# The gate's softmax and mix moved into its first loop by quarters, and a triangular solve with VectorE's part in PSUM

### Which function is being tuned?

```python
M = where(strict_lower, kb @ k.T, 0)              # chunks of 32 tokens, 512 of them over batch and heads
T = solve_triangular(eye + M, eye, lower=True, unit_diagonal=True)
...
h1 = gelu(concat([hidden, stats]) @ mlp1_w.T + mlp1_b)
logits = h1 @ mlp2_w.T + mlp2_b                   # 4 per token and head
p = softmax(logits / softplus(logit_temp), -1)
p = maximum(p, 0.02)
p = p / sum(p, -1)
o = p0 * local_short + p1 * local_long + p2 * delta_out + p3 * v_direct
o = o + sigmoid(conv_res_logit) * local_short
o = o * rsqrt(mean(o * o, -1) + eps) * norm_w     # then @ o_w.T
```

### What was edited?

In the solve VectorE's three chunks live in six PSUM banks; GpSimd's chunk stays in SBUF. Every four rows are copied to SBUF, and TensorE turns them while the substitution goes on. The low half is now formed by TensorE, which subtracts the stored high half in PSUM; ScalarE stores both halves.

```diff
+        minus_ident = sb("minus_ident16", [P, P], F16)
+        whole = ctx.enter_context(nc.psum_tensor("dl", [P, 8 * 512], F32))
+        bank = [whole[:, n * 512:n * 512 + 512] for n in range(8)]
+        t_ps = whole[:, 2 * 512:].rearrange("p (t c j) -> p t c j", c=CT - 1, j=C)
 
         pe_steps = sem("dl_pe_steps")
...
-            dve.wait_ge(t_one, CT)
+            nc.vector.memset(whole[:, 2 * 512:], 0.0).then_inc(t_clear, 1)
+            dve.wait_ge(t_clear, 1)
+            for c in range(CT - 1):
+                first = 2 * 512 + c * C
+                ones = whole[:, first:first + (C - 1) * ((CT - 1) * C + 1) + 1:(CT - 1) * C + 1]
+                nc.vector.memset(ones, 1.0).then_inc(t_one, 1)
+            dve.wait_ge(t_one, CT - 1)
+
             for s in range(C - 1):
-                substitute(nc.vector, step, nu, t_u, tmp, s, 0, 3)
-            for m in range(C // 4):
-                dve.wait_ge(tt_hi, m + 1)
-                nc.vector.tensor_tensor(
-                    tt[:, :, 1, :].rearrange("p t (h n) -> p t h n", h=H)[:, :, :, 4 * m:4 * m + 4],
-                    bank[m % 8][:].rearrange("p (n t h) -> p t h n", n=4, h=H),
-                    tt[:, :, 0, :].rearrange("p t (h n) -> p t h n", h=H)[:, :, :, 4 * m:4 * m + 4],
-                    ALU.subtract).then_inc(tt_lo, 1)
+                substitute(nc.vector, step, nu, t_ps, tmp[:, 0:768], s, 0)
+                if s % 4 == 2:
+                    step.settle()
+                    nc.vector.tensor_copy(t_u[:, s - 2:s + 2, 0:CT - 1, :], t_ps[:, s - 2:s + 2]).then_inc(t_stored, 1)
 
         @block.gpsimd
...
             for m in range(C // 4):
-                act.wait_ge(tt_turned, m + 1)
-                nc.scalar.activation(tt[:, :, 0, :].rearrange("p t (h n) -> p t h n", h=H)[:, :, :, 4 * m:4 * m + 4],
-                                     bank[m % 8][:].rearrange("p (n t h) -> p t h n", n=4, h=H),
-                                     ACT.Copy).then_inc(tt_hi, 1)
+                for a, ready, stored in ((0, tt_turned, tt_hi), (1, tt_rest, tt_lo)):
+                    act.wait_ge(ready, m + 1)
+                    nc.scalar.activation(
+                        tt[:, :, a, :].rearrange("p t (h n) -> p t h n", h=H)[:, :, :, 4 * m:4 * m + 4],
+                        bank[m % 2].rearrange("p (n t h) -> p t h n", n=4, h=H), ACT.Copy).then_inc(stored, 1)
 
         @block.tensor
...
                 last.then_inc(nu_turned, 1)
-            pe.wait_ge(sub_dve, 2 * (C - 1))
-            pe.wait_ge(sub_pool, 2 * (C - 1))
             for m in range(C // 4):
+                pe.wait_ge(t_stored, m + 1)
+                pe.wait_ge(sub_pool, 2 * (4 * m + 3))
+                if m >= 2:
+                    pe.wait_ge(tt_lo, m - 1)
                 for s in range(4):
-                    last = nc.tensor.transpose(bank[m % 8][:, s * P:s * P + P], t_u[:, 4 * m + s].rearrange("p c j -> p (c j)"), g.ident[:])
+                    last = nc.tensor.matmul(bank[m % 2][:, s * P:s * P + P],
+                                            t_u[:, 4 * m + s].rearrange("p c j -> p (c j)"), g.ident[:],
+                                            start=s == 0, stop=False, skip_group_check=True)
                 last.then_inc(tt_turned, 1)
-
-
-def substitute(engine, step, nu, t_u, tmp, s, c0, c1):
-
-    n, rows, cols = c1 - c0, C - 1 - s, s + 1
-    part = tmp[:, c0 * 256:c0 * 256 + n * rows * cols].rearrange("p (t c j) -> p t c j", c=n, t=rows)
-    factor = nu[:, s, :].rearrange("p (c t) -> p t c", c=CT)[:, s + 1:C, c0:c1]
+                pe.wait_ge(tt_hi, m + 1)
+                pe.wait_ge(t_pool, 1)
+                nc.tensor.matmul(
+                    bank[m % 2], minus_ident[:],
+                    tt[:, :, 0, :].rearrange("p t (h n) -> p n t h", h=H)[:, 4 * m:4 * m + 4],
+                    start=False, stop=True, skip_group_check=True).then_inc(tt_rest, 1)
+
+
+def substitute(engine, step, nu, t_rows, tmp, s, c0):
+
+    n, rows, cols = t_rows.shape[2], C - 1 - s, s + 1
+    part = tmp[:, 0:n * rows * cols].rearrange("p (t c j) -> p t c j", c=n, t=rows)
+    factor = nu[:, s, :].rearrange("p (c t) -> p t c", c=CT)[:, s + 1:C, c0:c0 + n]
     if s:
         step.settle()
     step(engine.tensor_tensor(part, factor.unsqueeze(3).to_broadcast([P, rows, n, cols]),
-                              t_u[:, s:s + 1, c0:c1, 0:cols].to_broadcast([P, rows, n, cols]), ALU.mult))
+                              t_rows[:, s:s + 1, :, 0:cols].to_broadcast([P, rows, n, cols]), ALU.mult))
     step.settle()
-    below = t_u[:, s + 1:C, c0:c1, 0:cols]
+    below = t_rows[:, s + 1:C, :, 0:cols]
     step(engine.tensor_tensor(below, below, part, ALU.add))
 
```

```diff
         added, w_scaled = sem("gt_added"), sem("gt_w_scaled")
         block = ctx.enter_context(nc.Block())
         units = lambda x: x[:].rearrange("p t (h d) -> p (t h) d", d=DH)
-        Q = U // 4
-        CUT = 88
+        QUARTERS = 4
+        Q = U // QUARTERS
+        UNITS = B
+        PER = UNITS // QUARTERS
+        quarter = lambda y, q: units(y)[:, Q * q:Q * q + Q, :]
+        logits_of = lambda q: ex[:, Q * q:Q * q + Q, :]
+        four = lambda y, n, q: y[:, n, Q * q:Q * q + Q].unsqueeze(2).to_broadcast([P, Q, 4])
 
         turned_weights = (((hs_w[:, 0], hs_w[:, 1]), bank[0][:, 0:P]),
...
-                                     ).then_inc(sq2_ready, 1)
+
+            def keep_stats(i):
+                act.wait_ge(st_turned, i + 1)
+                nc.scalar.activation(stt[:, i % 2], bank[i % 2][:, 0:2 * P], ACT.Copy).then_inc(stt_ready, 1)
+
+            def exponent(q):
+                act.wait_ge(e_in, q + 1)
+                act.wait_ge(temp_ready, 1)
+                nc.scalar.activation(logits_of(q), logits_of(q), ACT.Exp, scale=temp[:, 3:4]).then_inc(e_out, 1)
+
+            def square(q):
+                act.wait_ge(mixed, q + 1)
+                if q >= 2:
+                    act.wait_ge(sq2_read, q - 1)
+                nc.scalar.activation(sq[:, q % 2], quarter(g.short, q), ACT.Square).then_inc(sq2_ready, 1)
+
+            keep_stats(0)
+            keep_stats(1)
+            for i in range(UNITS):
+                k = i % 2
+                act.wait_ge(h_ready, i + 1)
+                if i >= 2:
+                    act.wait_ge(h_lo, i - 1)
+                for n in range(2):
+                    last = nc.scalar.activation(h1[:, k, 2 * n:2 * n + 2, :].rearrange("p h n -> p (h n)"),
+                                                bank[2 + 2 * k + n][:], ACT.Gelu_apprx_tanh, bias=b1[:],
+                                                scale=1 / W_SCALE)
+                last.then_inc(gelu_done, 1)
+                act.wait_ge(gelu_done, i + 1)
+                if i >= 2:
+                    act.wait_ge(logits_ready, i - 1)
+                nc.scalar.activation(h16[:, k, 0].rearrange("p h n -> p (h n)"),
+                                     h1[:, k].rearrange("p h n -> p (h n)"), ACT.Copy).then_inc(h_hi, 1)
+                if i + 2 < UNITS:
+                    keep_stats(i + 2)
+                if i % PER == 0 and i:
+                    exponent(i // PER - 1)
+                if i % PER == 0 and i >= 2 * PER:
+                    square(i // PER - 2)
+            square(QUARTERS - 2)
+            exponent(QUARTERS - 1)
+            square(QUARTERS - 1)
             act.wait_ge(rms_in, 1)
...
+            def hidden_low(i):
+                k = i % 2
+                dve.wait_ge(h_hi, i + 1)
+                nc.vector.tensor_tensor(h16[:, k, 1].rearrange("p h n -> p (h n)"),
+                                        h1[:, k].rearrange("p h n -> p (h n)"),
+                                        h16[:, k, 0].rearrange("p h n -> p (h n)"), ALU.subtract).then_inc(h_lo, 1)
...
+            def below_maximum(q):
+                e = logits_of(q)
+                dve.wait_ge(logits_stored, PER * (q + 1))
+                step(nc.vector.tensor_tensor(e, e, b2[:].unsqueeze(1).to_broadcast([P, Q, 4]), ALU.add))
                 step.settle()
-                step(nc.vector.reciprocal(one[:, n], one[:, n]))
+                step(nc.vector.tensor_reduce(one[:, 0, Q * q:Q * q + Q], e, AX.X, ALU.max))
                 step.settle()
-                step(nc.vector.tensor_tensor(ex[:], ex[:], one[:, n].unsqueeze(2).to_broadcast([P, U, 4]), ALU.mult))
+                nc.vector.tensor_tensor(e, e, four(one, 0, q), ALU.subtract).then_inc(e_in, 1)
...
+            def probabilities(q):
+
+                e, p = logits_of(q), pr[:, Q * q:Q * q + Q, :]
+                dve.wait_ge(e_out, q + 1)
+                step(nc.vector.tensor_reduce(one[:, 0, Q * q:Q * q + Q], e, AX.X, ALU.add))
                 step.settle()
...
+                step(nc.vector.scalar_tensor_tensor(out=e, in0=four(one, 0, q), scalar=0.02, in1=e, op0=ALU.mult,
+                                                    op1=ALU.max))
+                step.settle()
```

(211 more changed lines are left out.)

### What did one profiled run look like?

One profiled execution on the slowest core, in us unless ns is written; L12 is line 12 of the kernel. 1 busy time (PEld: TensorE's weight loads), 2 busy tenths in 40 slices (PEclk: granted clock), 3 DMA queues, 4 the chain that ended last, 5 costly groups with the idle time before them and its releaser, 6 DMA issues. The chain is left out here.

```text
span 1286.5 us, 29364 instructions
## 1 busy us (share of the span) xinstructions
PE 835.6 (65%) x10578; PEld 608.0 (47%) x10578; DVE 847.5 (66%) x1857; ACT 588.7 (46%) x1098; POOL 484.5 (38%) x450
## 2 busy tenths in 40 slices
PE   3895660055663599949701468999986626988981
PEld 2554450044552256627601355665655625666660
DVE  6346769969987635652288846878785585555555
ACT  4565340066667733334512345565653613444443
POOL 0223537812000012424665032323231446777771
PEclk9996555579995589978955668999998557999996
DMA  7110000022210366620000030000000201111117
GB/s 207 56 65 17 0 1 0 0 95 82 91 60 2 130 215 225 226 72 1 0 1 0 0 131 1 2 1 1 2 1 1 59 8 32 53 51 53 51 51 206
DMA packets 63663, 72.40 MB, mean 56 GB/s; under 512 B 7192, under 2 KB 52272, under 8 KB 63072
## 3 DMA queue, kind: packets, MB, share of 16 engines
q1 hardware_dynamic: 59040, 61.98, 14.6%
q0 software_dynamic: 4544, 9.32, 2.6%
HBM read 43.36 MB, written 13.24 MB: 44 GB/s over the span
## 5 line engine op out<-in xcount | busy, mean ns | idle before, releaser
L1870 POOL TENSOR_TENSOR xes<-xes,xrs 128x1024 f32<-128x1024 f32 x32 | 60.9, 1902 | 168.4 <-DVE xrs L1941 168.4
L2278 ACT ACTIVATE fh<-ff 128x512 f32<-128x512 f32 x71 | 42.4, 597 | 105.0 <-PE ff L80 105.0
L2239 POOL DMA_INDIRECT ff_y<-fys,fto_row x71 | 75.5, 1063 | 26.5 <-issue 18.9
L2226 POOL DMA_INDIRECT fxg<-ff_rows,ffrom_row x71 | 69.3, 976 | 25.7 <-issue 20.4
L2437 DVE COPY fys<-ff 128x128 f32<-128x128 f32 x71 | 20.7, 291 | 72.7 <-PE ff L2528 72.7
L78 PE MATMUL ff<-fxb,expert_w 128*128 128x128 f16 x284 | 65.5, 231 | 0.0
L80 PE MATMUL ff<-fxb,expert_w 128*128 128x128 f16 x284 | 65.3, 230 | 0.0
L2512 PE MATMUL ff<-fone_hot,fb1h 128*128 x284 | 63.8, 225 | 0.7
L79 PE MATMUL ff<-fxb,expert_w 128*128 128x128 f16 x284 | 63.2, 223 | 0.0
L1077 ACT ACTIVATE wide_tt<-s_tt 32x256 f16<-32x256 f16 x128 | 53.0, 414 | 8.7 <-POOL wide_ak L983 6.8
L1413 PE MATMUL fir<-fir_pick,fir_rows_out 128*128 128x64 f32 x256 | 55.7, 299 | 0.0
(11 more groups left out here) (494 smaller groups left out, 3621.9 us busy)
## 6 DMA issues: line engine op xcount, KB each, us to landing
toep<-fir_rows SPq DMA_DIRECT2D x32, 646.0 KB, 3.9
expert_halves<-expert_half SPq DMA_DIRECT2D x8, 512.0 KB, 2.6
s_vb<-vb SPq DMA_DIRECT2D x16, 256.0 KB, 2.3
s_ak<-ak SPq DMA_DIRECT2D x16, 256.0 KB, 2.3
wide_ak<-arena SPq DMA_DIRECT2D x16, 256.0 KB, 2.3
expert_w<-expert_halves SPq DMA_DIRECT2D x4, 1024.0 KB, 9.4
arena<-ff_y SPq DMA_DIRECT2D x8, 512.0 KB, 7.3
x_tok<-in_x SPq DMA_DIRECT2D x4, 512.0 KB, 5.1
```

The costliest lines, as they stand in the source:

```text
L1870: nc.gpsimd.tensor_tensor(heads(es, i), heads(es, i), rs[:, i % DEEP].unsqueeze(2).to_broadcast([P, XH, SKV]), ALU.mult).then_inc(p_ready, 1)
L2226: nc.gpsimd.indirect_dma_start(xg[:, b % XBUF], None, rows_store.ap(), bass.IndirectOffsetOnAxis(from_row[:, b:b + 1], axis=0)).then_inc(g ...
L2239: nc.gpsimd.indirect_dma_start(y_store.ap(), bass.IndirectOffsetOnAxis(to_row[:, b:b + 1], axis=0), ys[:, b % YBUF], None).then_inc(scatte ...
```

### What were the times without the change?

| | |
|---|---|
| median of 3 runs | 1292.57 us (1288.66 to 1293.27) |
| the profiled execution's own time | 1288.27 us |
| its span | 1286.5 us |
| VectorE busy | 847.5 us (66%) |
| TensorE busy | 835.6 us (65%) |
| ScalarE busy | 588.7 us (46%) |
| GpSimd busy | 484.5 us (38%) |
| granted TensorE clock, mean share of full speed | 0.804 |

### What did the forecast say?

VectorE was taken to bound the solve and, alone, the changed gate. From 1292.6 us, 12 us less in the solve and 33 us less in the gate gave about 1248 us; range 1238 to 1266.

### What happened to the run time?

Faster: a run takes 2.7% less time than it did.

The changed kernel takes 1256.45 us (median of 4 runs, 1254.26 to 1257.88) against 1291.94 us (1288.66 to 1293.27): ratio 0.9727, 95% interval 0.9704 to 0.9751, so 35.5 us less. The profiled execution took 1256.32 us, its span is 1254.6 us. The page shows VectorE busy 833.6 us and GpSimd 389.2 us.

What follows compares the result with a forecast made beforehand.

Steps and rivals of the forecast that it cites:

- Solve: VectorE's solve: PSUM operations at undisturbed price, about 46 us in place of 58; copies +4.5, tail -3.5, net -12 us.
- Mix: Gate's mix: VectorE alone, without GpSimd, takes eight operations of 1024 elements at 1.22 us for each quarter.
- Loop: Gate's loop: VectorE alone is the bound, about 18 us for each loaded quarter, four quarters about 72 us.
- Start and tail of the gate: Gate: start some 3 us later through ScalarE's table loads, and one quarter's tail of 16 us after the loop.
- Losing by low halves that queue behind the mix on VectorE: Gate's loop: TensorE, ScalarE stall, loaded quarter 30 us; PSUM no faster, copies on top: about 1305 us; slower 0.03.

### Why was the prediction right, and where a term was mis-sized?

The forecast was 1248 us with a range of 1238 to 1266, by 12 us in the solve and 33 us in the gate; measured were 1256.45 us, by 11.5 and 21.1 us within the two stages on the traces.

The main cause of the measured gain is in two places. In the gate three quarters of the softmax and mix now run inside the first layer's loop: what follows the last logits fell from 55.5 to 16.8 us, while the loop grew from 68.6 to 84.9 us and starts 1.3 us later, 21.1 us in all. In the solve VectorE no longer works against GpSimd on SBUF, and the turning runs along with it: 11.5 us, 8.4 of them in VectorE's chain and 3.1 in the tail. Each part was run alone: the solve's part gave 11.7 us (1277.33 us against 1289.04), the gate's part 19.2 us (1269.88 us). Of the gate's 21.1 us, about 8 come from dropping GpSimd from the mix: in the kernel before with only that and the same in the solve done, the mix took 30.7 us in place of 38.1 and the gate 128.6 us (563.75 to 692.34 us) in place of 136.6. The other 13 us belong to the rest of the gate's edit. It moves work into the loop, and it also has a shorter softmax (one reciprocal in place of two) and takes GpSimd out of the low halves; no run takes these apart. Of the 35.5 us by which the trace is ahead at the first normalising, 0.7 more come from a shorter clearing ahead of the solve (3072 elements in 2.62 us, 4096 in 3.47 us before); the remaining 2.2 us lie before the solve and between it and the gate, where the diff changes nothing, and their cause is open.

- Solve, forecast that operations on PSUM go at the price of undisturbed SBUF operations. Right: 765 elements take 0.96 us instead of 1.27 us, while GpSimd still works beside VectorE until 229.31 us, and 768 elements take 0.94 and 0.96 us in PSUM and 0.96 us in SBUF with GpSimd away. The sum of this step was not worked out cleanly: 32,736 elements at 1.04 ns and 62 fixed parts of 0.16 us are 44 us and not 46, and 12 us less for the operations, 4.5 more for the copies and 3.5 less for the tail are 11 us and not 12. Measured were 43.9 us for the 62 operations and 2.2 us between them, so the 46 us is right by a term that the forecast does not state; with the eight copies it is 50.0 us, where the operations alone took 58.4 before, and the tail takes 4.5 us instead of 7.6. That the cause is the neighbour and not a slow SBUF is shown by the kernel before with all four chunks on VectorE alone, still in SBUF: 57.6 us for a third more elements. In the mix of the kernel before VectorE's first operation of 2816 elements took 3.09 us from 656.37 us, and GpSimd's beside it took 5.31 us:

```profile
656.42 5.31 POOL L1776 TENSOR_TENSOR short<-short,pr 128x1280 f32<-128x1280 f32 x1 [11.11 <-DVE pr L1644]
```

  The Trainium skill, in "SBUF — State Buffer", section "SBUF: two separate sides", says that a VectorE operation with two SBUF inputs and a GpSimd operation that reads SBUF shut each other out for the whole instruction. The trace of before agrees where the mix was shared: VectorE's first operation went undisturbed, and from then on all took 5.2 to 5.8 us on both engines. It agrees in the changed solve, where each VectorE operation has one input in PSUM and goes undisturbed. In the old solve the lock was not that complete: one step of 765 and 255 elements took 2.70 us (227.62 to 230.32 us), less than the 3.2 us that the two operations of each engine at these sizes take in the changed solve, added up (0.95, 0.96, 0.62 and 0.68 us); there the measurement decides.
- Mix, forecast that VectorE alone is not slower than both engines. Right: with GpSimd's share of solve and mix given to VectorE in the kernel before, the mix took 30.7 us instead of 38.1 and the kernel 1281.27 us instead of 1289.04.
- Loop, forecast that VectorE alone bounds it, at 18 us a loaded quarter and 72 us in all. This is the term that was mis-sized: from the first stored statistics to the last logits it took 84.9 us. VectorE's own work in a loaded quarter was 15.7 to 16.9 us, no more than forecast, but it stood still for 4.1, 5.1 and 5.1 us. The forecast counted ScalarE's table loads at the block's start and not those inside the loop, and not that ScalarE works in order: gelu of the quarter's second batch stood behind the exponential, which waited for VectorE's difference from the maximum, behind a square and behind a table load. The wait view of VectorE in the loaded quarters (waited for: us in total, times, longest):

```profile
engine line waited for: us in total, times, longest us
DVE h L1633 <- ACT h L1572: 16.7, 4, 5.1
```

  (The fourth wait in it, 2.45 us, is the one ahead of the first loaded quarter.) With nothing but the exponential and square moved one batch later in ScalarE's order, the quarters took 18.0, 19.1 and 19.0 us, close to the 18 forecast, and the kernel 1248.79 us. Of the loop's miss of 12.9 us, 8.6 are the order of ScalarE by these quarters; 2.2 are the first quarter, which took 20.2 us where 18 were counted, as 6.9 us pass on VectorE before the first low half.
- Start and tail of the gate, forecast 3 us later and 16 us. Measured: the first statistics are stored 13.8 us after the block's first operation instead of 12.5, so 1.3 us later: the 5.25 us for which VectorE waits for ScalarE's table loads there stand in place of waits of 1.2, 1.7 and 0.9 us before. The tail is 16.8 us.
- Losing by low halves that queue behind the mix on VectorE, forecast as the strongest way to be slower, with a loaded quarter of 30 us. A quarter took 22.3 us at most. The queue was there: in the last two loaded quarters the first low half began 1.5 and 2.9 us after its high half was stored (603.56 to 605.07 and 624.34 to 627.27 us), as the mix's additions stood ahead of it, and the exponential on ScalarE waited for what followed. It cost that much only because ready gelu work stood behind that exponential: with the exponential moved, a low half still waited up to 2.4 us (619.70 to 622.06 us) and the quarter took 19.0 us. The forecast's 1305 us for this case does not follow from its terms: with three quarters of 30 us and the copies they give 1300 us, with four 1312 us.

The Trainium skill, in "ScalarE: Activation LUTs", section "What ACT_TABLE_LOAD costs", gives 1.28 us for the load and 1.38 us for a drain, 2.66 us in all for each switch. The trace agrees with the first number (1.28 us) and shows no drain, and the measurement decides: the load begins 0.02 us after the square's end at 608.74 us, and gelu starts 0.01 us after the load's end. By the Trainium skill's total the two switches of a loaded quarter would have cost 5.3 us, an estimate; by the rows they take 2.6 us, and the first of them is hidden in ScalarE's wait for VectorE.

### What carries over to other kernels?

Sharing elementwise work between VectorE and GpSimd in SBUF can be worth less than nothing: compare the shared time with VectorE's undisturbed price for the whole, as here 38.1 us shared and 30.7 us alone in the mix. If both must work, give VectorE one operand in PSUM, which freed both engines in the solve here. When work is put into a loop, write down each engine's order for one turn and look for an operation that waits for another engine while ready work of the next turn stands behind it; counting busy time finds the bound, not these gaps.

### What was unexpected of the hardware?

GpSimd's operations in the solve also went at about half their time once VectorE's operands were in PSUM: 255 elements took 0.62 and 0.68 us instead of 1.22 and 1.27 us, and its whole chunk, begun 3.0 us before VectorE's first operation, was done 16.4 us before VectorE's last one. And a PSUM destination cost VectorE nothing: 693 elements were added in 0.89 us in PSUM both with GpSimd busy beside it (at 210.09 us) and after GpSimd had ended (at 230.84 us).
